# Graph propagation with one-hot matmuls: four one-hot buffers and joins three or four pairs back

### What is the reference?

```python
def _propagate(all_emb, rows, cols, vals):
    acc = all_emb
    x = all_emb
    for _ in range(N_LAYERS):          # 3
        x = jax.ops.segment_sum(vals[:, None] * x[cols], rows, num_segments=N_NODES)
        acc = acc + x
    return acc / (N_LAYERS + 1)
...
users_emb = all_users[users] + _upsample_nearest(mm_users[users])
items_emb = all_items + _upsample_nearest(mm_items)
rating = users_emb @ items_emb.T + bias_user[users] + bias_item.T
return jax.nn.sigmoid(rating)          # [1024, 12500]
```

### Which lines change?

There are four one-hot buffers in place of two; the two new ones lie in `new`, which is not read in a first half after its first pairs have copied it. Joins come three pairs back in the first layer and four in the other two, with three or four pairs of PSUM banks (`SLOT`). The refill of the small rings, and in the first layer `place`, move to the third or fourth pair of each half body with them. The look-up goes from one piece of 16 matmuls after every fourth pair to four matmuls after each pair; its one-hots are made in two parts of 512, and the run numbers have two buffers and are loaded half a loop body earlier. GpSimd clears `new` only after TensorE's mark that the layer's joins are done.

```diff
--- before.py
+++ after.py
@@ -116,6 +116,9 @@
 XT = PARTS * F
 NB = 500
 MT = BATCH // P
+AHEAD = [3, 4, 4]
+SLOT = [[0, 1, 2, 0, 1, 2, 0, 1]] + 2 * [[0, 1, 2, 3, 0, 1, 2, 3]]
+SINCE = [[next(b for b in range(1, 9) if of[(d - b) % 8] == of[d]) for d in range(8)] for of in SLOT]
 RATINGS = [(c, min(NB, SIDE - c)) for c in range(0, SIDE, NB)]
 
 
@@ -201,13 +204,14 @@
         first_off = sb("first_off", [1, P * UCOLS // IU], I32)
 
         idx = [ring[:, b * 1024:(b + 1) * 1024].bitcast(BF16) for b in range(2)]
-        hot = [ring[:, 2048 + s * 1024:3072 + s * 1024].bitcast(BF16).rearrange("p (k e) -> p k e", k=2) for s in range(2)]
+        hot = [of[:, a:a + 1024].bitcast(BF16).rearrange("p (k e) -> p k e", k=2)
+               for of, a in ((ring, 2048), (ring, 3072), (new, 0), (new, 1024))]
         msg = ring[:, 4096:4096 + 16 * ROW].rearrange("p (s w) -> p s w", w=ROW)
         msg_sums = ring[:, 4096:4096 + 16 * ROW].rearrange("p (d a w) -> p d a w", a=4, w=HROW)[:, :, :, 0:2 * F]
         msg_lanes = ring[:, 4096:4096 + 16 * ROW].bitcast(BF16).rearrange("p (s a w) -> p s a w", a=2, w=2 * HROW)[:, :, :, 4 * F:2 * HROW]
         vring = ring[:, 8224:8288].rearrange("p (h e) -> p h e", h=2)
         dring = ring[:, 8288:8304].bitcast(I32).rearrange("p (h e) -> p h e", h=2)
-        runs_r = ring[:, 8304:8816].bitcast(BF16)
+        runs_r = [ring[:, a:a + 512].bitcast(BF16) for a in (8304, 9856)]
         rhot = ring[:, 8816:9840].bitcast(BF16).rearrange("p (k e) -> p k e", k=2)
         found = ring[:, 9840:9856].rearrange("p (h e) -> p h e", h=2)
         super_f = ring[0:1, 8960:8960 + CHUNKS]
@@ -321,7 +325,7 @@
         s_taken = sem("s_taken")
         s_clean = sem("s_clean")
         s_idx = [sem(f"s_idx{b}") for b in range(2)]
-        s_drow = sem("s_drow")
+        s_drow = [sem(f"s_drow{h}") for h in range(2)]
         s_rhot = sem("s_rhot")
         s_found = sem("s_found")
         s_looked = sem("s_looked")
@@ -502,16 +506,28 @@
             for layer in range(LAYERS):
                 done = layer * CHUNKS
                 sp.wait_ge(s_x3, (layer + 1) * SPLITS)
-                with sp.Fori(0, BODIES) as i:
+                def runs(i, h):
+                    sp.wait_ge(s_rhot, i * 4 + (2 * h + 2))
+                    sp.sem_inc(s_sppace, 1)
+                    sp.dma_start(runs_r[h], runs_d[0:1, bass.ds(i * (16 * P) + (CH0 + h * 8) * P, 8 * P)].broadcast_to([P, 8 * P])).then_inc(s_drow[h], 16)
+
+                def lanes(i, final):
                     for h in range(2):
-                        if layer == 0:
-                            sp.wait_ge(s_rhot, i * 2 + (h + 1))
-                            sp.sem_inc(s_sppace, 1)
-                            sp.dma_start(runs_r, runs_d[0:1, bass.ds(i * (16 * P) + (CH0 + h * 8) * P, 8 * P)].broadcast_to([P, 8 * P])).then_inc(s_drow, 16)
+                        if layer == 0 and not (final and h == 1):
+                            runs(i + h, 1 - h)
                         for b in range(2):
                             sp.wait_ge(s_hots, i * 8 + (layer * DUOS + h * 4 + b * 2 + 2))
                             sp.sem_inc(s_sppace, 1)
                             sp.dma_start(idx[b], lanes_d[0:1, bass.ds(i * (16 * CHUNK) + (CH0 + h * 8 + b * 4) * CHUNK, 4 * CHUNK)].broadcast_to([P, 4 * CHUNK])).then_inc(s_idx[b], 16)
+
+                if layer == 0:
+                    runs(0, 0)
+                    with sp.Fori(0, BODIES - 1) as i:
+                        lanes(i, False)
+                    lanes(BODIES - 1, True)
+                else:
+                    with sp.Fori(0, BODIES) as i:
+                        lanes(i, False)
                 for h in range(2):
                     sp.wait_ge(s_scat[h], 128 * BODIES * (layer + 1))
 
@@ -643,7 +659,7 @@
                         if c == 0:
                             act.wait_ge(s_ringed, i * 2 + (layer * BODIES * 2 + h + 1))
                         if n % 2 == 0:
-                            act.wait_ge(s_added, i * 8 + (layer * DUOS + n // 2 + 3))
+                            act.wait_ge(s_added, i * 8 + (layer * DUOS + n // 2 + 5))
                         for b in range(BLOCK):
                             of = msg[:, n, b // 2 * HROW + b % 2 * F:b // 2 * HROW + b % 2 * F + F]
                             last = nc.scalar.activation(of, of, ACT.Copy,
@@ -726,6 +742,7 @@
                             out=posts[:, :], out_offset=bass.IndirectOffsetOnAxis(ap=dring[:, h, c:c + 1], axis=0),
                             in_=msg[:, n, :], in_offset=None).then_inc(s_scat[h], 16)
                 pool.wait_ge(s_taken, (layer + 1) * SPLITS)
+                pool.wait_ge(s_marked, layer + 1)
                 pool.memset(new[:, :], 0.0).then_inc(s_clean, 1)
 
             pool.wait_ge(s_whoidx, 1)
@@ -1126,11 +1143,11 @@
 
             dve.wait_ge(s_uoff, 16)
             dve.sem_inc(s_hots, 4)
-            dve.sem_inc(s_rhot, 1)
+            dve.sem_inc(s_rhot, 4)
             dve.sem_inc(s_found, 2)
-            dve.sem_inc(s_sent, 2)
+            dve.sem_inc(s_sent, 4)
             dve.sem_inc(s_msg, 16)
-            dve.sem_inc(s_added, 2)
+            dve.sem_inc(s_added, 4)
             dve.sem_inc(s_unit, 2)
             dve.sem_inc(s_add, 2)
             dve.sem_inc(s_digits, GOTS)
@@ -1172,22 +1189,24 @@
                 def join(sent, d):
 
                     dve.wait_ge(s_sent, sent)
-                    sums = psum[:, d % 2 * 2:d % 2 * 2 + 2, :].rearrange("p s (a e x f) -> p (s a) e f x", a=2, e=2, x=2)
+                    sums = psum[:, SLOT[layer][d] * 2:SLOT[layer][d] * 2 + 2, :].rearrange("p s (a e x f) -> p (s a) e f x", a=2, e=2, x=2)
                     nc.vector.tensor_reduce(msg_sums[:, d, :, :].rearrange("p a (e f) -> p a e f", f=F), sums, AX.X, ALU.add).then_inc(s_added, 1)
 
-                def run_hots(landed, looked):
-
-                    dve.wait_ge(s_drow, landed)
-                    if looked is not None:
-                        dve.wait_ge(s_looked, looked)
+                def run_hots(i, h, part, first=False):
+
+                    if part == 0:
+                        dve.wait_ge(s_drow[h], i * 16 + 16)
+                    if not first:
+                        dve.wait_ge(s_looked, i * 4 + (2 * h + part - 1))
+                    at = slice(part * 4 * P, (part + 1) * 4 * P)
                     for k in range(2):
-                        last = nc.vector.tensor_scalar(rhot[:, k, :], runs_r, lane_f[:, k:k + 1], None, ALU.is_equal)
+                        last = nc.vector.tensor_scalar(rhot[:, k, at], runs_r[h][:, at], lane_f[:, k:k + 1], None, ALU.is_equal)
                     last.then_inc(s_rhot, 1)
 
                 def place(i, h):
 
-                    dve.wait_ge(s_looked, i * 2 + (h + 1))
-                    nc.vector.tensor_reduce(found[:, h, :], psum[:, 4 + h, 0:8 * PARTS].rearrange("p (c x) -> p c x", x=PARTS),
+                    dve.wait_ge(s_looked, i * 4 + (2 * h + 2))
+                    nc.vector.tensor_reduce(found[:, h, :], psum[:, 6 + h, 0:8 * PARTS].rearrange("p (c x) -> p c x", x=PARTS),
                                             AX.X, ALU.add).then_inc(s_found, 1)
                     dve.wait_ge(s_found, i * 2 + (h + 3))
                     nc.vector.tensor_tensor(dest_m[:, bass.ds(i * 16 + h * 8, 8)], found[:, h, :], dest_m[:, bass.ds(i * 16 + h * 8, 8)],
@@ -1212,25 +1231,28 @@
                         for j in range(4):
                             d = h * 4 + j
                             dve.wait_ge(s_sent, i * 8 + (layer * DUOS + d + 1))
-                            if not (first and d < 2):
-                                join(i * 8 + (layer * DUOS + d + 1), (d + 6) % 8)
+                            if not (first and d < AHEAD[layer]):
+                                join(i * 8 + (layer * DUOS + d + 5 - AHEAD[layer]), (d - AHEAD[layer]) % 8)
                             if j % 2 == 0:
                                 dve.wait_ge(s_idx[j // 2], i * 32 + (layer * BODIES * 2 + h + 1) * 16)
+                            if first and d == 2:
+                                dve.wait_ge(s_taken, layer * SPLITS + 2)
                             for k in range(2):
-                                last = nc.vector.tensor_scalar(hot[d % 2][:, k, :], idx[j // 2][:, j % 2 * 2 * CHUNK:(j % 2 + 1) * 2 * CHUNK],
+                                last = nc.vector.tensor_scalar(hot[d % 4][:, k, :], idx[j // 2][:, j % 2 * 2 * CHUNK:(j % 2 + 1) * 2 * CHUNK],
                                                                lane_f[:, k:k + 1], None, ALU.is_equal)
                             last.then_inc(s_hots, 1)
-                            if j == 1:
+                            if j == AHEAD[layer] - 1:
                                 if layer == 0:
                                     place(i, h)
                                 refill(i, h, first)
                             if first and d < SPLITS:
```

(58 more changed lines are left out.)

### What did one profiled run look like?

How to read it: one execution, slowest core, us unless ns; L and a number is a source line. 1 busy time by engine, 2 the same in 40 slices (tenths; PEclk the granted TensorE clock), 3 DMA queues, 4 the chain that set the end, 5 groups by cost and what they waited for, 6 DMA issues and landing times.

```text
span 6105.6 us, 177116 instructions
## 1 busy us (share of the span) xinstructions
PE 4044.0 (66%) x58261; PEld 3617.0 (59%) x58262; DVE 5274.2 (86%) x7719; ACT 4119.1 (67%) x10170; POOL 2388.2 (39%) x2110
## 2 busy tenths in 40 slices
PE   5500111105777777899867776699967677779987
PEld 4400111104667667799856666599966666679982
DVE  9999999997777777899987777799987777789998
ACT  0055555525665655799867777699977777779977
POOL 0044333203666666300067777600037777730000
PEclk9855555557888888899988888899988888889999
DMA  9600000004566565666566666666656666666669
GB/s 332 274 4 0 0 0 0 0 0 127 174 179 177 174 182 172 161 161 160 128 175 193 193 194 193 184 159 159 159 129 193 197 193 195 194 159 159 160 168 336
DMA packets 740582, 931.05 MB, mean 152 GB/s; under 512 B 68989, under 2 KB 585886, under 8 KB 740144
## 3 DMA queue, kind: packets, MB, share of 16 engines
q1 hardware_dynamic: 647552, 675.42, 42.1%
q0 software_dynamic: 92672, 254.01, 11.2%
q10 hardware_dynamic: 304, 1.00, 0.1%
HBM read 539.05 MB, written 391.19 MB: 152 GB/s over the span
## 4 chain that ended last, share of the span: by engine, by line
PE 32%; DVE 28%; issue 22%; DMA 11%; ACT 5%; DVEq 1%; POOL 1%; POOLq 0%; SPq 0%; ACTq 0%
PE psum L1491 10%; DMA posts<-ring 8%; PE psum L1454 7%; DVE store L1012 5%; PE psum L1485 5%; DVE ring L1176 4%; DVE ring L1220 4%; ACT ring L649 4%; PE psum L1456 3%; PE psum L1438 3%; DVE store L990 3%; DVE total L807 3%; DVE store L991 2%; DMA out<-new 2%; PE psum L1480 2%
## 5 line engine op out<-in xcount | busy, mean ns | idle before, releaser
L725 POOL DMA_INDIRECT posts<-ring x1920 | 1968.4, 1025 | 2217.3 <-ACT ring L649 1718.2
L649 ACT ACTIVATE ring<-ring 128x64 f32<-128x64 f32 x7680 | 1918.4, 335 | 924.3 <-DVE ring L1176 904.8
L1454 PE MATMUL psum<-store,ring 128*128 x15360 | 1846.6, 239 | 746.5 <-DVE ring L1220 663.5
L1454 PEld LDWEIGHTS psum<-store,ring 128*128 128x128 bf16 x15360 | 1565.5, 110 | 871.6 <-issue 846.0
L1456 PE MATMUL psum<-store,ring 128*128 x15360 | 1754.4, 209 | 0.0
L1456 PEld LDWEIGHTS psum<-store,ring 128*128 128x128 bf16 x15360 | 1458.7, 106 | 46.6
L1176 DVE TENSOR_REDUCE ring<-psum 128x512 f32<-128x1024 f32 x960 | 1170.9, 1220 | 313.5 <-PE psum L1456 303.9
L1491 PE MATMUL psum<-ring 128*128 128x64 bf16 x15168 | 998.5, 225 | 1.4 <-DVE ring L1258 1.4
L1491 PEld LDWEIGHTS psum<-ring 128*128 128x128 bf16 x15168 | 959.7, 167 | 8.3 <-DVE ring L1258 1.8
L1220 DVE TENSOR_SCALAR ring<-ring,lane_f 128x1024 bf16<-128x1024 bf16 x1920 | 871.7, 495 | 12.9 <-DMA ring<-lanes_d 12.8
L708 POOL TENSOR_TENSOR ring<-store 128x1024 f32<-128x1024 f32 x157 | 370.3, 2359 | 799.6 <-DVE store L991 364.0
(11 more groups left out here) (232 smaller groups left out, 4123.9 us busy)
## 6 DMA issues: line engine op xcount, KB each, us to landing
ring<-lanes_d SPq DMA_DIRECT2D x480, 512.0 KB
ring<-posts SPq DMA_DIRECT2D x240, 516.0 KB, 3.8
store<-posts SPq DMA_DIRECT2D x234, 516.0 KB, 3.9
out<-new SPq DMA_DIRECT2D x96, 500.0 KB, 8.4
posts<-store SPq DMA_DIRECT2D x2, 20640.0 KB, 115.8
posts<-store SPq DMA_DIRECT2D x2, 20124.0 KB, 88.7
posts<-ring POOLq DMA_INDIRECT x1920
ring<-runs_d SPq DMA_DIRECT2D x80, 256.0 KB
```

What stands on the lines that cost most here:

```text
L649: last = nc.scalar.activation(of, of, ACT.Copy, scale=vring[:, h, c * BLOCK + b:c * BLOCK + b + 1])
L725: pool.indirect_dma_start(out=posts[:, :], out_offset=bass.IndirectOffsetOnAxis(ap=dring[:, h, c:c + 1], axis=0), in_=msg[:, n, :], in_off ...
L1454: pe.matmul(psum[:, c, b * 2 * F:(b + 1) * 2 * F], of, xflat[:, bass.ds(at_d[c] * F + k * XT, 2 * F)], start=(k == 0), stop=False, skip_gr ...
```

### What were the times without the change?

| | |
|---|---|
| time, median of 3 (range) | 6108.61 us (6102.73 to 6109.93) |
| profiled execution: its time, its span | 6107.54 us, 6105.6 us |
| busy: VectorE, ScalarE, TensorE, GpSimd | 5274.2 us (86%), 4119.1 (67%), 4044.0 (66%), 2388.2 (39%) |
| scatter starts on GpSimd (L725) | 1920, mean 1025 ns |
| `sums` (L1454, L1456) | 1846.6 and 1754.4 us busy |
| `join` (L1176) | 960, mean 1220 ns; 313.5 us idle before, 303.9 of it until TensorE's L1456 |
| one-hots (L1220) | 1920, mean 495 ns (two for one pair) |

### What happened to the run time?

Run time went down by 3.2%.

The kernel with the change takes 5911.67 us (median of 8 runs, 5902.75 to 5917.49); the kernel before took 6106.27 us beside it (8 runs). The ratio is 0.9681, 95% interval [0.9671, 0.9692]: 195 us less.

A forecast was written before the change was run, and what follows sets the result against it. The prediction took the busier engine, TensorE at 2.8 us a pair, to bound the first layer's first half, with GpSimd's 2.52 us close beneath the later layers; 6108 - 163 - 64 = 5881, say 5885 us, range 5790 to 5995.

The forecast's parts named there:

- the two engines' waits on each other: First layer's first half: VectorE's 0.82 us and TensorE's 0.48 us of waiting a pair would no longer feed each other.
- TensorE would be the limit at 2.8 us a pair: First layer's first half: a pair falls from 3.31 to 2.8 us, TensorE still a little ahead of the others.
- its predicted limit: First layer's first half: TensorE needs 3.31 - 0.48 = 2.83 us a pair at granted clock 0.84.
- the slower case: First layer, TensorE's clock at 0.7: busy 3.08 us plus 0.42 us of issue make 3.5 us a pair.
- The term of 163 us: First layer's first half: (3.31 - 2.8) us a pair x 320 pairs = 163 us gained.
- the later layers would gain 64 us: Later layers' first halves: deeper buffers bring 0.1 us a pair, half of at most some 0.2, over 640 pairs.
- GpSimd's floor of 2.52 us a pair: First halves: GpSimd starts a scatter every 1.26 us, 2.52 us a pair, close beneath the later layers' 2.74 us.
- the strongest way to a slower kernel: First layer: TensorE's clock falls to 0.7, time near 6170 us if later layers gain nothing; slower overall given 0.06.

### Why was the prediction right, and what in it was off?

The forecast was 5885 us, between 5790 and 5995: in the first layer's first half (the 640 scatters of messages) VectorE and TensorE would no longer wait for each other, and TensorE would be left as the limit at 2.8 us a pair, for 163 us; the first halves of the later layers would gain 64 us from the deeper buffers. Measured were 5911.67 us, from 6106.27.

**The main cause.** In the first layer's first half GpSimd ran dry. TensorE did its look-up in one piece after every fourth pair, and VectorE, only two pairs back, stood still with it; ScalarE then had nothing to scale, and GpSimd nothing to scatter for about 3 us at a time. The change closed these holes: GpSimd's occupation by scatter starts rose from 80% to 96%, and that half fell from 1068.1 to 873.0 us, by 195 us. Of 0.30 us that a scatter start gained on the mean, 0.27 us is these holes. What the rest of the kernel gained and gave back nearly cancels, so this is also the gain of the whole. There it stopped, since GpSimd's starts of scatters, 1.35 to 1.37 us apart on the mean in all three layers, were the next limit: in single runs on a second chip the same half took 788.5 us with every second scatter left out, and 850.0 us with all scatters at half the bytes.

**Which part did it.** Either one. On the second chip the kernel before took 6132.92 us. With only the look-ups spread behind the pairs (and their run numbers loaded earlier), joins two pairs back as before, the kernel took 0.9714 of that and the first half 893.5 us; with only the depth and the look-up in one piece, 0.9724 and 898.8 us. With both the ratio was 0.9681 and the half 873.0 us on the first chip. So the parts don't add up: they remove the same holes in two ways.

**That the two engines' waits on each other would go** was right for VectorE: it had waited 146.9 us of 600 for sums and look-ups, and no such wait is listed any more. TensorE's waits for VectorE did not go; they went from 60.8 to 82.5 us of 600. As TensorE isn't the limit (below), they need not cost time.

**That TensorE would be the limit at 2.8 us a pair** was wrong as a mechanism, though near in size. The half ran at 873.0 / 320 = 2.73 us a pair, and it is GpSimd that sets this: with half the scatter starts it ran at 2.46 us, with TensorE's work unchanged. TensorE's need had been worked out at the granted clock of before, 0.84; in the kernel after the clock was 0.95 there. Only with the look-up left in one piece, at a clock of 0.80, did TensorE come near its predicted limit (2.81 us a pair, busy 87%). The forecast's own figures for TensorE do not agree either: 2.83 us is 3.31 without its waits, but busy and issue time added, as it did for the slower case, make 2.57 + 0.42 = 2.99 us. That 2.8 lay near 2.73 is in part luck. The term of 163 us was too small by 32 us.

**That the later layers would gain 64 us** was the term that failed: they gained 8 us. The step at fault is GpSimd's floor of 2.52 us a pair, taken from two starts in a row that were 1.26 us apart. Not all starts are so short: some take 1.15 to 1.22 us in place of 0.96, and there is a longer pause after every 112 (below); in the second layer after the change the two add 0.04 us each to the mean distance. With them the mean was 1.35 to 1.37 us and the floor 2.7 us, which the later layers had already reached: GpSimd was occupied 97% of their windows before the change as well. A busy share of 75% hid it, as the 0.30 us ahead of each start is not counted as busy. A sign of it stood in the trace of before: VectorE's refill waited 134.2 us for scatters to land in the second layer's first half and not at all in the first layer's.

**What was not foreseen** is the price of depth at the start of each half. The first join of a later layer comes 9.50 us after the first one-hots, 4.76 us before the change, and the scatters of the three layers start 11 us later in all. The misses cancel in part: 163 + 64 = 227 us forecast, 195 + 8 - 12 = 191 us in the two profiled executions. So the nearness of the sum is partly luck.

**That short look-ups between the pairs would lower TensorE's clock**, the strongest way to a slower kernel, did not come: the granted clock rose from 0.84 to 0.95 in the first layer. In the later layers it fell from 0.89 to 0.85, at no cost that shows, as TensorE isn't the limit there.

**What stays open.** With half the bytes in each scatter each first half was 2.5 to 2.8% shorter, 22 us in the second layer, in a single run on the second chip (30 to 33 us against kernels with the same second layer on that chip). About half to two thirds of this is a shorter pause after every 112 starts: the six pauses of that half cost 13 us in place of 28 to 33. Whether the pause waits for the transfers was not tried. Nor was it tried whether a scatter start costs GpSimd its time by the start or by its 128 rows.

### What carries over to other kernels?

Before sizing the gain of deeper buffers, work out the rate of the slowest stage of the chain over a long stretch, the unrecorded time ahead of each instruction included; the distance of two instructions in a row is a lower bound only. Where one stage of a loop waits for the end of the chain to give its buffers back, suspect that end; give it less work, as here half the starts, and see whether the loop gets faster. And when two parts of a change attack the same holes, try each alone: here either one would have brought about nine tenths.

### What did the runs show of the hardware?

A scatter of 128 rows costs GpSimd about 1.0 us and another 0.30 us ahead of it, and the bytes hardly matter: 444.28 us for 444 starts with whole rows, 451.34 us for 452 with half rows. The Trainium skill, DMA: Bandwidth & Descriptors, section SWDGE vs HWDGE vs iDMA, says that for DMAs issued from GpSimd the descriptors are computed in software on that engine. The trace agrees in that a start occupies GpSimd for the same 1.00 us with whole and with half rows.

What I had not expected is a pause of GpSimd after every 112 scatter starts, in every kernel. The timeline of GpSimd, before and after the change, with the start ahead of the pause:

```profile
3270.23 1.22 POOL L725 DMA_INDIRECT posts<-ring  x1 [0.30 <-issue]
3275.97 0.97 POOL L725 DMA_INDIRECT posts<-ring  x1 [4.52 <-issue]
```

```profile
3229.82 1.22 POOL L741 DMA_INDIRECT posts<-ring  x1 [0.30 <-issue]
3236.37 0.96 POOL L741 DMA_INDIRECT posts<-ring  x1 [5.32 <-issue]
```

For these two the profile names no releaser; ahead of some others it names ScalarE. In the second layer before the change they come at 3275.97, 3427.88, 3580.76, 3732.82 and 3884.06 us, each 112 starts after the one before; after the change at 3083.87, 3236.37, 3387.43, 3538.47 and 3689.87 us, again 112 starts apart. With half the bytes they were still 112 starts apart, and the start distances at the pauses, 3.5 to 8.5 us after the change, became 2.8 to 4.8 us. With every second scatter left out they were 112 starts apart too, now 224 chunks and 223 to 277 us within a layer, with distances of 4.6 to 4.9 us: so they go by the number of starts, not by chunks or time. What causes them was not tried.
